# First layer of a four-layer graph network: plain float32 incidence product, mixing summed in PSUM, reordered tables, eleven extra matmuls on ones

**Profile.** How to read it: one execution, slowest core, us unless ns; L and a number is a source line. 1 busy time by engine, 2 the same in 40 slices (tenths; PEclk the granted TensorE clock), 3 DMA queues, 4 the chain that set the end, 5 groups by cost and what they waited for, 6 DMA issues and landing times.

```text
span 350.7 us, 5513 instructions; the slowest of 8 cores (346.5 to 350.7 us)
## 1 busy us (share of the span) xinstructions
PE 334.6 (95%) x1721; PEld 281.4 (80%) x1721; DVE 260.2 (74%) x591; ACT 207.1 (59%) x389; POOL 241.8 (69%) x349
## 2 busy tenths in 40 slices
PE   6498799999999999999999999999999999999995
PEld 2486688888887888888888888888998889778884
DVE  5788998775757566759686868688888857988745
ACT  4538555264367768655864736685774578738442
POOL 4562468499894686839968356797766799895272
PEclk9679899999999999999999999999999999999998
DMA  6990006120343443271441140650067306270343
GB/s 139 300 307 7 0 7 161 44 91 2 91 119 104 122 154 90 60 217 40 120 148 50 44 120 30 179 169 30 3 153 221 122 2 195 77 260 23 108 150 120
DMA packets 26179, 38.39 MB, mean 109 GB/s; under 512 B 7843, under 2 KB 9123, under 8 KB 26150
## 3 DMA queue, kind: packets, MB, share of 16 engines
q1 hardware_dynamic: 26150, 38.04, 36.5%
HBM read 29.64 MB, written 8.39 MB: 108 GB/s over the span
## 4 chain that ended last, share of the span: by engine, by line
PE 80%; POOL 6%; DVE 4%; issue 4%; DMA 3%; ACT 1%; SPq 1%; DVEq 0%; POOLq 0%; ACTq 0%
PE ps L835 23%; PE ps L836 22%; PE ps L837 22%; PE ps L859 6%; POOL w_lo L1897 4%; PE ps L896 4%; PE ps L862 2%; DMA x_in<-x 2%; DMA raw<-w_t 1%; DVE x_res L1696 1%; POOL row_lo L1897 1%; POOL rstd L1919 1%; DVE normed L1786 0%; ACT col_hi L1166 0%; SPq L703 0%
## 5 line engine op out<-in xcount | busy, mean ns | idle before, releaser
L835 PE MATMUL ps<-w_hi,col_hi 128*128 128x512 f32 (+1 forms) x288 | 114.9, 399 | 0.8 <-DVE x_res L1696 0.3
L836 PE MATMUL ps<-w_lo,col_hi 128*128 128x512 f32 (+1 forms) x288 | 112.1, 389 | 0.0
L837 PE MATMUL ps<-w_hi,col_lo 128*128 128x512 f32 (+1 forms) x288 | 112.0, 389 | 0.0
L1897 POOL TENSOR_TENSOR w_lo<-raw,w_hi 128x512 fp32r<-128x512 f32 x40 | 53.2, 1346 | 23.3 <-ACT w_hi L1166 23.2
L835 PEld LDWEIGHTS ps<-w_hi,col_hi 128*128 128x128 f32 x288 | 55.0, 191 | 12.8 <-issue 0.9
L837 PEld LDWEIGHTS ps<-w_hi,col_lo 128*128 128x128 f32 x288 | 55.1, 191 | 11.5
L836 PEld LDWEIGHTS ps<-w_lo,col_hi 128*128 128x128 f32 x288 | 55.2, 192 | 10.2
L1166 ACT ACTIVATE col_hi<-ps 128x512 fp32r<-128x512 f32 (+1 forms) x66 | 36.9, 568 | 35.6 <-PE ps L862 16.6
L859 PE MATMUL ps<-adj_both,row_hi 128*128 128x256 f32 x128 | 31.7, 336 | 6.3 <-DVE deg L1524 6.3
L835 PE MATMUL ps<-w_hi 128*128 128x512 f32 (+1 forms) x100 | 35.5, 355 | 0.1
L836 PE MATMUL ps<-w_lo,w_hi 128*128 128x512 f32 (+1 forms) x100 | 34.7, 347 | 0.0
(11 more groups left out here) (196 smaller groups left out, 706.2 us busy)
## 6 DMA issues: line engine op xcount, KB each, us to landing
out<-x_res SPq DMA_DIRECT2D x31, 256.0 KB, 2.6
x_in<-out SPq DMA_DIRECT2D x24, 256.0 KB, 3.0
x_res<-out SPq DMA_DIRECT2D x16, 256.0 KB, 3.5
raw<-wk SPq DMA_DIRECT2D x14, 256.0 KB, 4.5
raw<-w SPq DMA_DIRECT2D x12, 256.0 KB, 3.9
x_in<-x SPq DMA_DIRECT2D x8, 256.0 KB, 3.1
raw<-w_t SPq DMA_DIRECT2D x8, 256.0 KB, 4.7
raw<-w0a SPq DMA_DIRECT2D x4, 256.0 KB, 6.9
```

What stands on the lines that cost most here:

```text
L835: nc.tensor.matmul(out_ap, lhs_hi, rhs_hi, start=start, stop=False, **checks)
L836: nc.tensor.matmul(out_ap, lhs_hi, rhs_lo, start=False, stop=False, **checks)
L837: return nc.tensor.matmul(out_ap, lhs_lo, rhs_hi, start=False, stop=stop, **checks)
L1897: return Q.tensor_tensor(out_ap, full, f32(hi), ALU.subtract)
```

**Timings so far.**

- time, median of 3 runs: 352.36 us (352.27 to 352.49)
- the profiled execution's own time: 352.48 us
- its span, slowest core (core 6): 350.7 us
- spans and mean granted TensorE clock: core 6: 350.7 us, 0.978; core 0: 350.3, 0.978; core 4: 349.9, 0.979; core 2: 349.1, 0.983; core 1: 348.2, 0.989; core 7: 347.9, 0.985; core 5: 346.6, 0.989; core 3: 346.5, 0.989
- busy on core 6: PE 334.6 us (95%), weight loads 281.4 (80%), VectorE 260.2 (74%), GpSimd 241.8 (69%), ScalarE 207.1 (59%)
- chain that ended last, by engine: PE 80%, GpSimd 6%, VectorE 4%, issue 4%, DMA 3%, ScalarE 1%

**Reference program.**

```python
# x (128, 64, 512), adj (128, 64, 64), float32
def hypergraph_conv(x, adj, W, b):          # layer 0 calls it twice: 512 -> 1024 -> 512
    H = (adj != 0)
    w = adj.reshape(N, -1)[:, :C]           # first row of each graph's adj
    xw = x @ W.T
    Dn = einsum('nce,ne->nc', H, w);  Dn = where(Dn > 0, 1 / Dn, 0)
    Be = H.sum(axis=1);               Be = where(Be > 0, 1 / Be, 0)
    m = Be[:, :, None] * einsum('nce,nch->neh', H, xw)
    return Dn[:, :, None] * einsum('nce,neh->nch', H, m) + b

# layer 0
h = relu(layernorm(x))
h1 = layer_norm(relu(hypergraph_conv(h, adj, W1, b1)), gamma, beta)
x = x + hypergraph_conv(h1, adj, W2, b2) + h
# layer 1: x + three graph convolutions; layer 2: x + attention diffusion, 3 steps; layer 3: x + mean aggregation
```

**Patch.**

- `hyp`: the two float32r matmuls on the high and low part of H B^-1 become one plain float32 matmul of 129 columns. VectorE no longer splits the reciprocal sizes and the weight row, nor writes a second scaled matrix, nor adds the two degree columns; ScalarE takes the relu of the degree as part of its `hyp` step, and its `deg` step is gone.
- `adj0` in group 0: three matmuls of 128 columns a block into one PSUM place instead of one of 256 and one of 128, so VectorE makes the low part in one operation (`lo_of`) instead of two (`low_part`). Group 1 keeps the old form.
- Every table is reordered. In the opening the loads of x for slots 0 to 2 go before adj, x of slot 3 goes behind eleven weight fetches, the second adj load goes ahead of most fetches, and VectorE splits slot 1's rows ahead of `hyp`.
- Eleven float32r matmuls on ones, 512 columns each, into a PSUM bank that nothing reads (`spin`): four after `warm`, four after the first `hyp`, three after the second. The function's `hold` stands in no table.

```diff
 
 ORDER = {
     "sync": [
-        ("load_x", 0, 0), ("load_x", 0, 1), ("load_adj", 0, 0), ("load_x", 0, 2), ("fetch", 0), ("fetch", 1),
-        ("load_x", 0, 3), ("fetch", 2), ("fetch", 3), ("load_adj", 0, 1), ("fetch", 4), ("fetch", 5), ("fetch", 6),
-        ("fetch", 7), ("cols", 0), ("fetch", 8), ("vectors", 0), ("fetch", 9), ("fetch", 10), ("fetch", 11),
...
+        ("load_x", 0, 1), ("load_x", 0, 0), ("load_x", 0, 2), ("load_adj", 0, 0), ("fetch", 0), ("load_adj", 0, 1),
+        ("fetch", 1), ("fetch", 2), ("fetch", 3), ("fetch", 4), ("fetch", 5), ("fetch", 6), ("fetch", 7), ("cols", 0),
+        ("fetch", 8), ("fetch", 9), ("load_x", 0, 3), ("fetch", 10), ("fetch", 11), ("vectors", 0), ("load_adj", 1, 0),
+        ("fetch", 12), ("fetch", 13), ("fetch", 14), ("fetch", 15), ("vectors", 1), ("load_x", 1, 0), ("load_x", 1, 1),
...
     "tensor": [
-        ("warm", 4), ("hyp", 0, 0), ("adj0", 0, 0), ("hyp", 0, 1), ("adj0", 0, 1), ("lin1a", 0, 0), ("lin1a", 0, 1),
-        ("lin1", 0, 0), ("hyp", 0, 2), ("hyp", 0, 3), ("adj0", 0, 2), ("lin1", 0, 1), ("lin1a", 0, 2), ("lin1", 0, 2),
...
+        ("warm", 4), ("spin", 4), ("hyp", 0, 0), ("spin", 4), ("adj0", 0, 0), ("hyp", 0, 1), ("spin", 3),
+        ("adj0", 0, 1), ("lin1a", 0, 0), ("lin1a", 0, 1), ("lin1", 0, 0), ("hyp", 0, 2), ("adj0", 0, 2),
+        ("lin1", 0, 1), ("hyp", 0, 3), ("lin1a", 0, 2), ("adj0", 0, 3), ("lin1", 0, 2), ("lin1a", 0, 3), ("tra", 0, 0),
+        ("tra", 0, 1), ("vecsum", 0), ("lin1", 0, 3), ("const", 0), ("lina", 0, 0), ("trb", 0, 0), ("trb", 0, 1),
...
     "scalar": [
-        ("norm", 0, 0), ("norm", 0, 1), ("split", 0, 0), ("split", 0, 1), ("hyp", 0, 0), ("adj0x", 0, 0),
-        ("adj0x", 0, 1), ("split", 0), ("split", 1), ("hyp", 0, 1), ("split", 2), ("split", 3), ("adj0x", 0, 2),
-        ("norm", 0, 2), ("split", 0, 2), ("deg", 0, 0), ("adj0x", 0, 3), ("split", 4), ("split", 5), ("split", 6),
...
+        ("norm", 0, 0), ("split", 0, 0), ("norm", 0, 1), ("split", 0, 1), ("hyp", 0, 0), ("adj0x", 0, 0), ("split", 0),
+        ("hyp", 0, 1), ("split", 1), ("adj0x", 0, 1), ("split", 2), ("split", 3), ("adj0x", 0, 2), ("adj0x", 0, 3),
+        ("split", 4), ("split", 5), ("split", 6), ("split", 7), ("norm", 0, 2), ("split", 0, 2), ("hyp", 0, 2),
...
     "vector": [
         ("stats", 0, 0), ("stats", 0, 1), ("hprep", 0, 0), ("hprep", 0, 1), ("sizes", 0, 0), ("binc", 0, 0),
-        ("split", 0, 0), ("hyp", 0, 0), ("binc", 0, 1), ("stats", 0, 2), ("stats", 0, 3), ("split", 0, 1),
-        ("adj0x", 0, 0), ("hyp", 0, 1), ("adj0x", 0, 1), ("split", 1), ("hprep", 0, 2), ("adj0x", 0, 2), ("split", 3),
-        ("adj0x", 0, 3), ("hprep", 0, 3), ("sizes", 0, 1), ("split", 5), ("split", 7), ("binc", 0, 2), ("binc", 0, 3),
-        ("ones", 0), ("lin1", 0, 0), ("hyp", 0, 2), ("beta", 0), ("const", 0), ("split", 8), ("beta", 1), ("split", 9),
...
+        ("split", 0, 0), ("split", 0, 1), ("hyp", 0, 0), ("hprep", 0, 2), ("stats", 0, 2), ("ones", 0), ("binc", 0, 1),
+        ("adj0x", 0, 0), ("hyp", 0, 1), ("adj0x", 0, 1), ("split", 1), ("split", 3), ("adj0x", 0, 2), ("adj0x", 0, 3),
+        ("split", 5), ("const", 0), ("split", 7), ("hprep", 0, 3), ("sizes", 0, 1), ("binc", 0, 2), ("stats", 0, 3),
+        ("hyp", 0, 2), ("binc", 0, 3), ("beta", 0), ("split", 8), ("beta", 1), ("lin1", 0, 0), ("adj0hi", 0, 2),
...
@@ -346,9 +347,9 @@
         adj_hi, adj_lo = adj_both[:, :, 0, :], adj_both[:, :, 1, :]
 
         inc_t = sb("inc_t", [P, SLOTS, P], F32R)
-        binc_w = sb("binc_w", [P, SLOTS, P + 2], F32R)
-        binc_hi, w_r = binc_w[:, :, 0:P], binc_w[:, :, P:P + 2]
-        binc_lo = sb("binc_lo", [P, SLOTS, P], F32R)
+        binc_w = sb("binc_w", [P, SLOTS, P + 1])
+        binc, w_sum = binc_w[:, :, 0:P], binc_w[:, :, P]
+        spare_lo = sb("spare_lo", [P, SLOTS, P], F32R)
 
         vecs = sb("vecs", [P, 4, F])
         b0a_bc, b0b_bc, b1_bc = vecs[:, 0:2, :], vecs[:, 2, :], vecs[:, 3, :]
@@ -384,8 +385,6 @@
         neg_mean2 = sb("neg_mean2", [P, SLOTS])
 
         size = sb("size", [P, 4, SLOTS])
-        w_sum = sb("w_sum", [P, SLOTS])
-        size_r = sb("size_r", [P, 2, SLOTS], F32R)
         deg = sb("deg", [P, 6, SLOTS])
         D_SUM, D_POS, D_SAFE, D_INV, D_ONE, D_OUT = range(6)
         score = sb("score", [P, 6, SLOTS])
@@ -446,6 +445,12 @@
         def halves(t):
             both = ps[:, t, :, :].rearrange("p a (k h n) -> p (a k) h n", h=2, n=P)
             return both[:, :, 0, :], both[:, :, 1, :]
+
+        def summed(t):
+            return ps[:, t, :, 0:2 * P]
+
+        def pairs(ap):
+            return ap.rearrange("p (b n) -> p b n", n=2 * P)
 
         def blocks(ap):
             return ap.rearrange("p (k n) -> p k n", n=P)
@@ -467,7 +472,7 @@
                      "pool_const adj_clear column_sums final_relu final_pool vi_sums vec_sums vec_const vec_out const_cols const_sum bk_loaded "
                      "ones vec_hi vec_lo")
 
-        s0 = sems("l0_", "inc w_sum size binc hyp m_hi d_sum d_pos degree "
+        s0 = sems("l0_", "inc w_sum size binc hyp m_hi m_lo degree "
                          "adj0 adj0_half adj0_hi adj0_lo corners relu2 stats2 moments2 deviation2 "
                          "norm2 tra tra_hi tra_lo lina trb trb_hi trb_lo linb rowb_hi rowb_lo adjb "
                          "res_b seedb")
...
@@ -853,7 +858,21 @@
                 return first(g) and t == 0
 
 
-            def mix_transposed(t, done=None):
+            def mix_summed(t, done):
+                for k in range(KB):
+                    at = summed(t)[:, k // 2, (k % 2) * P:(k % 2 + 1) * P]
+                    rows = slice(k * P, (k + 1) * P)
+                    nc.tensor.matmul(at, row_hi[:, t, rows], adj_hi[:, t, :], start=k % 2 == 0, stop=False,
+                                     skip_group_check=True)
+                    nc.tensor.matmul(at, row_hi[:, t, rows], adj_lo[:, t, :], start=False, stop=False, skip_group_check=True)
+                    last = nc.tensor.matmul(at, row_lo[:, t, rows], adj_hi[:, t, :], start=False, stop=True,
+                                            skip_group_check=True)
+                    if done is not None and k == 1:
+                        last.then_inc(done, 1)
+                return last
+
+
+            def mix_transposed(t):
                 for k in range(KB):
                     at = ps[:, t, k // 2, (k % 2) * 2 * P:(k % 2 + 1) * 2 * P]
                     nc.tensor.matmul(at, row_hi[:, t, k * P:(k + 1) * P],
@@ -861,8 +880,6 @@
                                      skip_group_check=True)
                     last = nc.tensor.matmul(at[:, 0:P], row_lo[:, t, k * P:(k + 1) * P], adj_hi[:, t, :],
                                             start=False, stop=True, skip_group_check=True)
-                    if done is not None and k == 1:
-                        last.then_inc(done, 1)
                 return last
 
 
@@ -902,16 +919,18 @@
                     pe.wait_ge(s0["binc"], i)
                     if not first(g):
                         pe.wait_ge(s0["rowb_lo"], i - SLOTS)
-                    nc.tensor.matmul(ps[:, t, 1, 0:P + 2], inc_t[:, t, :], binc_w[:, t, :], start=True, stop=False)
-                    nc.tensor.matmul(ps[:, t, 1, 0:P], inc_t[:, t, :], binc_lo[:, t, :], start=False, stop=True
+                    nc.tensor.matmul(ps[:, t, 1, 0:P + 1], f32(inc_t[:, t, :]), binc_w[:, t, :], start=True, stop=True
                                      ).then_inc(s0["hyp"], 1)
                 if name == "adj0":
 
                     wait_split_row(pe, 0, g, t)
-                    pe.wait_ge(s0["d_sum"], i)
+                    pe.wait_ge(s0["m_lo"], i)
                     if not first(g):
                         pe.wait_ge(s["final"], i - SLOTS)
-                    mix_transposed(t, s0["adj0"] if first(g) and t < OPENING else None).then_inc(s0["adj0"], 1)
+                    if first(g):
+                        mix_summed(t, s0["adj0"] if t < OPENING else None).then_inc(s0["adj0"], 1)
+                    else:
+                        mix_transposed(t).then_inc(s0["adj0"], 1)
                 if name == "lin1a":
 
                     if first(g) and t < OPENING:
@@ -1130,7 +1149,18 @@
                     nc.tensor.matmul(ps[:, 3, 1, :].rearrange("p (k n) -> p k n", n=P), ones[:],
                                      ones[:].unsqueeze(1).to_broadcast([P, KB, P]), start=True, stop=True)
 
+            def keep_clock(slot, passes):
+                for _ in range(passes):
+                    nc.tensor.matmul(ps[:, slot, 1, :].rearrange("p (k n) -> p k n", n=P), ones_r[:],
+                                     ones_r[:].unsqueeze(1).to_broadcast([P, KB, P]), start=True, stop=True)
+
             def prepare(name, v):
+                if name == "spin":
+                    pe.wait_ge(s["ones"], 2)
+                    keep_clock(3, v)
+                if name == "hold":
+                    pe.wait_ge(s0["corners"], 1)
```

(104 more changed lines are left out.)

178 lines of the change are left out of this document (73 added, 105 removed), and 121 rows, old and new, of the table ORDER.

**Forecast.** The opening was taken as bound by the first tiles' chain through VectorE, the loads and the clock. Terms of 2, 1.5 and 1.5 us sum to 5 us: 352.4 - 5 = 347.4 us, range 344.0 to 350.6.

**Effect.** New time over old: 0.991, so faster.

| | before | after |
|---|---|---|
| time, median | 352.43 us (352.27 to 353.07, 6 runs) | 349.3 us (348.24 to 351.13) |
| ratio | | 0.991, 95% interval 0.989 to 0.994 |
| span of the profiled execution, slowest core | 350.7 us | 347.3 us |
| spans, mean of the 8 cores | 348.65 us | 345.69 us |
| second tile's mixing starts, by core | 14.6 to 15.6 us | 12.8 to 13.6 us |

Faster by 0.9%, 3.1 us. In one of the six executions of the changed kernel the cores of one die ran at a lower clock and it took 367.61 us; such executions are left out of the ranges, the ratios and the times of the experiments, while the median of 349.3 us counts this one (349.15 us without it).

The account below looks back on a forecast made before the run.

Parts of the forecast that it names:

- what the opening saves reaches the end: TensorE, busy 95% of the span and full from about 46 us: opening savings reach the end if later stages keep pace.
- the second tile's mixing waits for a row split behind statistics that wait for a load; 2 us: Opening, mixing at 14.77 us after 4.15 us idle: putting the row split first in VectorE's table gives 2 us.
- the full clock behind the second mixing gives 1.5 us: TensorE from the second mixing to about 21 us: fillers hold the full clock, half of the saving counted, 1.5 us.
- the second fall of the clock, at 41 us, stays: After 1.91 us of TensorE idle at 41 us: half clock from 42 to 44 us left as is on slowest cores.
- one operation less of VectorE a tile gives 1.5 us: VectorE, nearly full from 27 to 45 us: one low-part operation instead of two, and no size splits, give 1.5 us.
- nothing on TensorE that matters changes: TensorE: the product as one float32 matmul and the fillers in pauses change nothing that matters; no time set for it.
- The way to the other side: Opening: VectorE meets adj and x loads before the second matrix, the clock falls, later tables stall; 354 us, slower 0.06.

**Why the prediction was right in direction, and where its size and its steps were off.**

The forecast was 347.4 us, a gain of 5 us; the kernel gained 3.1 us (352.43 to 349.3 us, ratio 0.991, 0.989 to 0.994). The direction came from the right mechanisms. That the size was no further off is in part luck: two terms were set too small or at nothing (what the clock gives back, and the work that the change adds to TensorE), and they pull in opposite directions.

**The main cause.** TensorE paused less in the first 50 us and kept its full clock there on most cores: on the mean of the eight cores of the profiled executions its idle time fell from 10.6 to 4.9 us and the loss to the half clock from 3.35 to 0.43 us. TensorE also got 5.4 us more to do, counted at the full clock, and 3.0 us of mean span were left. No part brings this alone. The eleven extra matmuls (fillers) alone in the old kernel left the time where it was (352.87 us, ratio 1.000). The new tables with the fillers but the old arithmetic gave 0.998. The new arithmetic with the fillers on the old tables was slower than the kernel before (354.59 us, ratio 1.006). And the whole change lost most of its gain without the fillers (ratio 0.997) or with the old mixing in its first group (0.997). The float32 incidence product was not tried alone: between two kernels with the new tables, the fillers and the old mixing it made 0.997 of 0.998, inside the noise. The ordering brings the tiles early, the arithmetic makes VectorE's part of the chain short enough for that order, and the fillers keep the clock in what is left of the pauses.

**Step: what the opening saves reaches the end.** Right. From 50 to 340 us TensorE idled 0.6 us before and 0.85 us after on the mean; the last stretch idled 4.2 us in both. The slowest core after the change lost 2 us in small waits there, more than any other.

**Step: the second tile's mixing waits for a row split behind statistics that wait for a load; 2 us.** Right in mechanism and size: the second mixing started at 14.6 to 15.6 us before and at 12.8 to 13.6 us after. But as a term to add up it was wrong. With the new tables and fillers but the old arithmetic the second mixing came nearly as early (13.1 to 14.6 us), and the time fell by 0.2% only, as the third and the fourth tile's mixing started 1.3 and 2.6 us later on the mean than with the new arithmetic, with VectorE late.

**Step: the full clock behind the second mixing gives 1.5 us.** The mechanism was right, the size too small. On the slowest core before, the first stretch at half clock (11.0 to 21.2 us) cost 3.2 us, and after the change that stretch was gone on all eight cores. Over the whole first 50 us the loss fell by 2.9 us on the mean. Leaving the fillers out of the changed kernel brought a loss of 3.9 us back: all eight cores fell to half clock at 9.5 to 12.2 us, and the idle time was greater too (6.6 us for 4.9), as at half clock the tiles' own matmuls take longer and the next step starts later (15.13 us in place of 12.93 on one core). The Trainium skill, "TensorE: Matmul & The Clock Gate", section "What's actually happening", has it that the full clock is released by activity and taken back after idle time, with two levels only; the traces agree, with every stretch at 1.00 or 0.50 and each fall in the first 50 us in a pause or behind one. A pause did not always bring a fall: in the kernel before the same 1.91 us stood on all eight cores, and the clock fell on three.

**Step: the second fall of the clock, at 41 us, stays.** Missed. In the kernel before TensorE waited 1.91 us for ScalarE ahead of the first transposes, and on three cores, the three slowest, the clock then fell and cost 1.7 us. In the new table two linear steps stand between the fourth tile's mixing and the transposes, and the transposes started with no pause on any core. Every kernel with the old tables had this pause, whatever its arithmetic, and none with the new tables had it. Two cores still fell to half clock, at 34.2 and 35.4 us, behind the pause ahead of the fourth mixing, and lost 1.7 us each.

**Step: one operation less of VectorE a tile gives 1.5 us.** Right, rather small. With the old mixing put back alone the time was 352.06 us, ratio 0.997 against 0.991 with the whole change, which is 2 us. With the old matmuls and only the second operation of VectorE left out (the product of high rows with the low matrix is then missing in the low part) it was 348.55 us, ratio 0.990. So the relief of VectorE is what counts in the new form of the mixing. It counts because VectorE is busy for 19.0 to 19.8 us of the 20 from 25 to 45 us, over the cores, and the matrix of the fourth tile stands in its table behind the low part of the third.

**Step: nothing on TensorE that matters changes.** Wrong, and by the account of TensorE's time the main reason why 5 us came out as 3: 8.5 us of idle time and half clock went, and 5.4 us of work came. The fillers are 2.7 us of it (in the old kernel alone: idle time down by 2.1 us, time unchanged). The incidence product as one float32 matmul is none of it: in the profile it is two records 0.11 us apart, as its two float32r matmuls were. The new mixing takes 1.36 us a tile on TensorE where the old took 0.95, 1.65 us for four tiles. How much of that is paid in time is less clear: the kernel with the old matmuls and one operation of VectorE had 0.65 us less of mean span than the change, and a ratio inside its interval. The columns are as many as before, 384 a block, but the matmuls are three where they were two, and here they follow each other at the pace of the weight loads. The old form and the new one, weight loads of one block and the first of the next:

```profile
9.25 0.19 PEld L859 LDWEIGHTS ps<-adj_both,row_hi 128*128 128x128 f32 x1 [0.96 <-DVE row_lo L1450]
9.36 0.19 PEld L862 LDWEIGHTS ps<-adj_both,row_lo 128*128 128x128 f32 x1
9.48 0.19 PEld L859 LDWEIGHTS ps<-adj_both,row_hi 128*128 128x128 f32 x1
```

```profile
13.11 0.19 PEld L865 LDWEIGHTS ps<-adj_both,row_hi 128*128 128x128 f32 x1 [0.56 <-issue]
13.22 0.19 PEld L867 LDWEIGHTS ps<-adj_both,row_hi 128*128 128x128 f32 x1
13.33 0.19 PEld L868 LDWEIGHTS ps<-adj_both,row_lo 128*128 128x128 f32 x1
13.44 0.19 PEld L865 LDWEIGHTS ps<-adj_both,row_hi 128*128 128x128 f32 x1
```

Loads start every 0.11 us in both, so a block takes 0.23 us with two and 0.33 us with three. The Trainium skill, "TensorE: Matmul & The Clock Gate", section "LDWEIGHTS (loading the stationary operand)", gives P/1.2 ns for P columns, by which 128 columns are an estimated 107 ns; the trace agrees in the spacing, 0.11 us, while one load's own record is 0.19 us long. About 1 us of the 5.4 us of work is in neither the fillers nor the mixing: every kernel with the new tables shows 0.8 to 1.6 us of it, the one with the old tables and the new arithmetic none, and its cause stays open.

**The way to the other side.** The forecast named 354 us if VectorE met loads ahead of the second tile's matrix and the clock fell all the same. That did not come: after the change VectorE prepared the second matrix at 10.27 us and took the third tile's statistics at 10.47 us on the slowest core without waiting for a load, and no core fell to half clock ahead of 34 us. A time like it, 354.59 us, came by another way, with the new arithmetic and the fillers on the old tables: the pauses of 2.5 to 3.2 us ahead of the second mixing and of 1.9 us ahead of the transposes stayed, and TensorE had the fillers and the longer mixing on top.

**What to carry to other kernels.**

Where a pause is followed by a stretch at half clock, price both, and look at what each removed pause leaves behind it. In these runs 2.7 us of fillers paid 2 us in the kernel whose pauses they left at about 1 us, and nothing in the one that still had a pause of 3.1 to 5.2 us behind them. When a change has several parts that meet in one chain, ask which of them are worth something alone; here terms read one by one from the profile did not add up. And compare the clock over many executions before a fall seen in one of them is made a cause. When a product is cut into narrower pieces, count its matmuls with their weight loads, and not its columns alone.

**What the runs showed that was not expected.**

- Matmuls of 128 columns that each load their weights start every 0.11 us, and so do the weight loads; a 256-column and a 128-column matmul together take 0.23 us, so splitting the first in two costs 0.1 us though no column is added.
- Less work on VectorE and fillers on TensorE made a kernel slower than the one before (ratio 1.006), with the old tables. The clock does not explain it: in the profiled execution it fell two or three times on every core (5.7 us lost against 3.35 us), but over ten executions its mean was 0.985, as in the kernel before, and the mean span was still 1.8 us longer. Which part of TensorE's added work makes up the difference was not settled.
- In the executions with the new tables and the old arithmetic, or with the old mixing, the mean granted clock was 0.993 and 0.994, most of the way from 0.984 to the 0.996 of the whole change, and the time was 0.2 and 0.3% shorter only. A clock that is held does not pay by itself where TensorE idles 3.1 and 2.3 us more in the first 50 us.
